# Own steps for the auxiliary work, pass 1 from query tile 3 down, and two PSUM banks each for the projections and for pass 1

## The chip, the cores and the metric

One NeuronCore of a Trainium2 chip runs the whole program. Its engines run their own instruction queues and meet only at semaphores: PE (TensorE, matmul), ACT (ScalarE), DVE (VectorE), POOL (GpSimd) and SP, whose queue issues the DMAs. The metric is device time of one execution in microseconds; for the kernel before it is 823.18 us, the median of three runs (822.27 to 826.36).

## What is computed

A transformer of two attention blocks, each followed by the same gated feed-forward block, on an input of 8 sequences of 512 rows of 128 values, all in fp32. Both attentions have 16 heads of 8 values and a causal mask; only the second turns its queries and keys (rope).

```
x = x + attn_a(layernorm(x));   x = x + ffn(layernorm(x))
x = x + attn_b(layernorm(x));   x = x + ffn(layernorm(x))

attn:  q, k, v = x @ Wq, x @ Wk, x @ Wv          (attn_b: q, k = rope(q), rope(k))
       probs = softmax(where(causal, q @ k.T * scale, -inf))
       out   = (probs @ v) @ Wo
ffn:   xr, xk = mu*x + (1-mu)*x_prev  (x_prev: the row before)
       out   = sigmoid(xr @ Wr) * (relu(xk @ Wk)**2 @ Wv)
```

## The kernel before

A **unit** is one sequence in one of the two layers: units 0 to 7 are the first layer, 8 to 15 the second. The program is a software pipeline that is written out in full: **body** u (-2 to 17) works on the scores of unit u, on the rest of the attention of u-1, on the output projection and feed-forward of u-2, and prepares u+1 and u+2. A body has four **slots** s, one for each group of four heads, and a slot has twelve **steps** i. Each engine has its own `body(u)` that walks slots and steps and issues what its tables put there, so the order on an engine is fixed by hand; waits are semaphores.

In step i of a slot PE runs unit i of **pass 1** for head group s (`pass1`, L333: scores of one query tile against the keys up to it, 48 rows of `aug`, into a ring of three PSUM banks `p1`) and unit i of **pass 2** for the group two slots earlier (`pass2`, L351: the same scores transposed, with the row maximum subtracted inside the matmul by three more rows, into a ring of three banks `p2`). `P1_LIST` and `P2_LIST` say which query or key tile and which heads unit i is; even heads lie on rows 0 to 63 of the array, odd heads on rows 64 to 127. DVE takes the row maximum of each unit of pass 1 (`row_max`, L616), which is all that pass 1 is for; POOL splits the maximum of a group in three bf16 parts (`split_max`, L768), PE transposes them (`max_t`), ACT copies them out, and SP writes them into `aug` (`put_max`, L290). Then pass 2 of the group may begin. ACT takes the exponential of each unit of pass 2 (`exps`, L485), POOL zeroes what the mask hides (`mask`, L786), and PE multiplies by v (`times_v`, L368, four tiles kt a slot, into the bank `pv`).

All else of PE goes through one PSUM bank, `shared`, in an order given by `ROUNDS` (L56; step, name, distance of the unit, part): `xn_t` (transposed layer norm), `qproj`, `kproj`, `vproj`, `max_t`, `onat` (attention output transposed back), `attn_t`, `oproj`, `fx_t`, `fk`, `fr`, `fv` (feed-forward). `bank_before` (L218) finds who used the bank before, and PE waits until that was taken out of it.

The layer norm runs through three engines: DVE sums (`stats`, `mean_var`), POOL makes the scale and the bias (`inv_std`, L805), ACT applies them (`normalise`, L549). Queries and keys are turned for every unit but unit 0: SP swaps halves by DMA (`swap`), DVE multiplies by the cosine table (`rotate_cos`), POOL by the sine table and adds (`rotate`); for the first layer the tables hold 1 and 0. The result is split in three bf16 parts (`cast_part` on ACT, `rest` on POOL), which SP sends to DRAM (`send_terms`) and fetches back into the layout of `aug` (`fetch_terms`).

## Time and profile before

| | us |
|---|---|
| median of three runs | 823.18 |
| the profiled execution, its own time | 821.57 |
| span in that profile | 819.6 |
| fill, until the first matmul of pass 1 | 44.7 |
| bodies 0 and 1 | 77.7 |
| bodies 2 to 14, together | 597.7 |
| body 15 | 39.8 |
| bodies 16 and 17, the drain | 59.7 |

PE is busy for 83% of the span, DVE 66%, ACT 67%, POOL 57%. A body of the steady part begins with the first step of slot 0 on PE. In the rows below a line such as `PE p L347 <- DVE rmax L628` says that PE, about to run a matmul of line 347 into `p`, waited for the DVE instruction of line 628 that writes `rmax`; `p` stands for `p1` and `p2` (numbers are left out of names), so line 347 is pass 1 and line 363 pass 2. A time in brackets is the idle time of that engine before the instruction.

### The profile page before, as it was taken

The page shows a single profiled execution, that of the slowest core. Times are in us where ns is not written, and L with a number is a line of the kernel's source. Part 1 is how long each engine was busy: PE and PEld are TensorE (multiplying, and loading weights), DVE is VectorE, ACT ScalarE, POOL GpSimd, SP SyncE. Part 2 cuts the span into 40 slices and gives each one's busy share as a digit, 9 for nine tenths or more (in the row PEclk, how much of TensorE's full clock was granted, in tenths as well). Part 3 has the DMA queues.
Part 4 walks back from the last instruction along what each step waited for, and adds up shares of the span by engine and source line. Part 5 has one row for each costly group of instructions (what it writes and reads, how often), then busy time and mean ns, then how long its engine had stood idle before and what let it go on. Part 6 is the DMA issues. An engine that isn't in the chain of part 4 may idle for free.

```text
span 819.6 us, 17146 instructions
## 1 busy us (share of the span) xinstructions
PE 679.3 (83%) x5440; PEld 291.6 (36%) x5440; DVE 543.9 (66%) x2446; ACT 547.0 (67%) x1185; POOL 466.9 (57%) x844
## 2 busy tenths in 40 slices
PE   2359798889898888889898888889898888989864
PEld 0113233434343333434343333434333333434233
DVE  3266777775868587676868587676768676777220
ACT  2326778676777677676777678676777777777711
POOL 3263856483857567483857567483856657444321
PEclk9999998999989899999999899999989998989885
DMA  6352323222232323222232323222232323110200
GB/s 189 98 140 67 119 71 113 65 63 78 67 118 67 98 67 116 62 58 88 67 117 67 98 66 118 61 59 86 67 117 67 98 66 108 51 41 23 79 13 13
DMA packets 53498, 66.06 MB, mean 81 GB/s; under 512 B 5280, under 2 KB 38944, under 8 KB 53280
## 3 DMA queue, kind: packets, MB, share of 16 engines
q1 hardware_dynamic: 53408, 64.97, 28.1%
q8 instruction: 43, 0.70, 0.4%
q14 instruction: 47, 0.39, 0.2%
HBM read 29.03 MB, written 27.26 MB: 69 GB/s over the span
## 4 chain that ended last, share of the span: by engine, by line
PE 60%; POOL 12%; DVE 8%; issue 8%; ACT 7%; DMA 2%; SPq 2%; POOLq 0%; ACTq 0%; DVEq 0%
PE pv L377 17%; PE p L347 10%; PE p L363 6%; PE shared L405 5%; PE shared L449 4%; PE shared L457 3%; DVE spill L628 3%; POOL rstd L813 2%; PE shared L436 2%; PE shared L416 2%; POOL probs L792 2%; PE shared L442 2%; PE shared L464 2%; ACT probs L496 2%; DVE bn L641 2%
## 5 line engine op out<-in xcount | busy, mean ns | idle before, releaser
L628 DVE CUSTOM_DVE_ANT_0 spill<-p,causal 128x128 bf16<-128x128 f32 (+3 forms) x1024 | 444.9, 485 | 175.0 <-PE p L347 171.9
L496 ACT ACTIVATE probs<-p 128x512 f32<-128x512 f32 (+2 forms) x768 | 373.5, 528 | 72.8 <-PE p L363 69.7
L792 POOL TENSOR_SCALAR_AFFINE_SELECT probs<-probs 128x512 f32<-128x512 f32 x256 | 165.8, 656 | 245.0 <-ACT probs L496 222.3
L347 PE MATMUL p<-aug 48*128 48x128 bf16 (+3 forms) x1024 | 244.2, 320 | 37.7 <-DVE rmax L628 28.4
L363 PE MATMUL p<-aug 51*128 51x512 bf16 (+3 forms) x1024 | 232.0, 317 | 12.5 <-ACT probs L496 10.1
L377 PE MATMUL pv<-probs,v_aug 128*32 128x512 f32 (+3 forms) x2048 | 209.4, 484 | 0.0
L347 PEld LDWEIGHTS p<-aug 48*128 48x128 bf16 x1024 | 72.6, 96 | 238.6 <-DVE rmax L628 134.4
L628 DVE DVE_READ_ACCUMULATOR2_ANT rmax<- 128x1 f32 x1024 | 84.5, 83 | 0.1
L363 PEld LDWEIGHTS p<-aug 51*128 51x128 bf16 x1024 | 69.5, 95 | 34.5 <-ACT probs L496 24.9
L377 PEld LDWEIGHTS pv<-probs,v_aug 128*32 128x32 f32 x2048 | 41.6, 111 | 60.6 <-issue 51.0
L557 ACT ACTIVATE xn<-x_mid,nbias,rstd 128x128 f32<-128x128 f32 x64 | 31.2, 493 | 35.4 <-POOL nbias L817 31.8
L405 PE MATMUL shared<-xn_t,w_all 128*128 128x512 f32 x64 | 41.3, 731 | 14.1 <-DVE gated L702 10.9
L519 ACT COPY qk<-shared 128x512 f32<-128x512 f32 x32 | 18.7, 585 | 44.9 <-PE shared L405 44.9
L416 PE MATMUL shared<-ident_b,nmax_p 128*12 128x128 bf16 x256 | 25.4, 223 | 23.8 <-ACT attn_t L533 16.7
L828 POOL TENSOR_TENSOR qk_rest<-qk_sw,rope 128x1024 f32<-128x1024 f32 x15 | 35.4, 2357 | 16.2 <-DMA qk_sw<-qk 16.2
L841 POOL TENSOR_TENSOR qk_rest<-qk_rot,parts 128x512 f32<-128x512 f32 x32 | 36.9, 1157 | 12.9 <-ACT parts L571 12.9
L529 ACT COPY nmax_t<-shared 12x512 bf16<-12x512 bf16 x64 | 36.1, 563 | 8.6 <-PE shared L416 8.6
L694 DVE TENSOR_TENSOR qk_rot<-qk,rope 128x512 f32<-128x512 f32 x32 | 22.1, 691 | 26.7 <-ACT qk L519 26.7
L557 ACT ACTIVATE xn<-x_sb,nbias,rstd 128x128 f32<-128x128 f32 x64 | 30.2, 484 | 10.1 <-POOL nbias L817 8.4
L843 POOL TENSOR_TENSOR parts<-qk_rest,parts 128x512 bf16<-128x512 f32 x32 | 37.0, 1157 | 0.0
L832 POOL TENSOR_TENSOR qk_rot<-qk_rot,qk_rest 128x1024 f32<-128x1024 f32 x15 | 35.4, 2359 | 2.2 <-POOL qk_rest L828 0.2
L457 PE MATMUL shared<-w_mix,fx 128*128 128x128 f32 x256 | 34.6, 291 | 0.8 <-ACT k_relu L542 0.7
(71 smaller groups left out, 698.0 us busy)
## 6 DMA issues: line engine op xcount, KB each, us to landing
aug<-terms SPq DMA_DIRECT2D x128, 192.0 KB, 3.8
terms<-parts SPq DMA_DIRECT2D x32, 384.0 KB, 3.2
terms<-parts SPq DMA_DIRECT2D x32, 256.0 KB, 3.2
qk_sw<-qk SPq DMA_DIRECT2D x30, 256.0 KB, 3.6
terms<-parts SPq DMA_DIRECT2D x32, 128.0 KB, 3.3
aug<-nmax_t SPq DMA_DIRECT2D x256, 3.0 KB
x_sb<-in_x SPq DMA_DIRECT2D x8, 256.0 KB, 5.7
out<-x_sb SPq DMA_DIRECT2D x8, 256.0 KB, 3.0
```

Of the source, the lines that this page charges most:

```text
L347: last = pe.matmul(out[:, n_, :], aug[row:row + TERM_ROWS, 0, pair, qt * P:(qt + 1) * P], aug[row:row + TERM_ROWS, 1, pair, 0:length], sta ...
L363: last = pe.matmul(p2[:, i % RING, m * width:(m + 1) * width], aug[row:row + AUG_ROWS, 1, pair, kt * P:(kt + 1) * P], aug[row:row + AUG_RO ...
L377: last = pe.matmul(pv[OW * j:OW * (j + 1), kt * P:SEQ], v_aug[:, kt, g // 2, g % 2, j, :], probs[g % 2][:, j, P_OFF[kt]:P_OFF[kt] + SEQ - ...
L405: last = pe.matmul(shared[:, :], weight(v, w), xn_t[v % 2][:, :], start=True, stop=True)
L416: last = pe.transpose(shared_b[0:4 * PARTS, tile_t(t)], nmax_p[:, t, :, :, :].rearrange("p a b k -> p (a b k)"), ident_b[:, :])
L457: last = pe.matmul(shared[:, tile_t(t)], fx[:, at:at + P], w_mix[:, 0, old, :], start=(old == 0), stop=(old == 1))
L496: act.activation(dst, src, ACT.Exp).then_inc(exp_done, 1)
L557: act.activation(xn[which][:, t * P:(t + 1) * P], x[:, t * P:(t + 1) * P], ACT.Identity, scale=rstd[which][:, t:t + 1], bias=nbias[which][ ...
L628: last = dve.tensor_tensor_reduce(out=spill[:, g % 2, GH * P * (qt * (qt + 1) // 2) + j * length:GH * P * (qt * (qt + 1) // 2) + (j + 1) * ...
L792: pool.affine_select(out=blk, in_=blk, compare_op=ALU.is_ge, fill=0.0, base=0, pattern=[[0, GH], [1, P]], channel_multiplier=-1).then_inc( ...
L841: pool.tensor_tensor(qk_rest[:, half], qk_rot[:, half], parts[:, 0, side, :], ALU.subtract).then_inc(rest0, 1)
L843: pool.tensor_tensor(parts[:, 2, side, :], qk_rest[:, half], parts[:, 1, side, :], ALU.subtract).then_inc(part2, 1)
```

## The change

The diff does several things at once.

- `P1_LIST` is turned round: query tile 3 (512 columns a matmul) comes first and tile 0 last. `p1` has two banks in place of three (`P1_RING`), counted through all groups; `p2` keeps three.
- `shared` has two banks, and the items of `ROUNDS` use them by turns (`bank_of`); `bank_before` looks back two items.
- `ROUNDS` and the steps of the auxiliary work on all engines are new: `times_v` moves from steps 2, 5, 8, 10 to 1, 4, 6, 9, `mask` to later steps, `oproj` to slot 0 step 10, `add_attn` and its `stats` to slot 1, `fr` to slot 2, `fx_t` and `fk` to steps 9 and 11 of slot 1, `vproj` to slot 0 of its own body, `rotate` to slot 0 and `rest` to slots 1 and 2, and the `stats` of a unit's first layer norm a slot earlier in the body before (`FIRST_BODY` is -3 for that).
- The layer norm is applied on POOL (`tensor_scalar`: subtract the mean, multiply by the scale); `nmean` and `nbias` go, and ACT no longer has a part in it.
- `v_nat` and `place_v` go: ACT copies `vproj` straight into `v_aug`, in two instructions, and `v_aug` holds two units.
- First-layer units aren't turned: ACT scales and copies `qproj` and `kproj` straight into `qk_rot`; no swap, no table products.
- SP sends the terms of the next unit (`send_terms`) just ahead of `put_max(u, 1)`, and swaps at the end of the body.

Two tables and SP's order, from the diff:

```diff
-P1_LIST = [(0, [0, 2]), (0, [1, 3]), (1, [0, 2]), (1, [1, 3])] + [(2, [j]) for j in range(4)] + [(3, [j]) for j in range(4)]
+P1_LIST = [(3, [j]) for j in range(4)] + [(2, [j]) for j in range(4)] + [(1, [0, 2]), (1, [1, 3]), (0, [0, 2]), (0, [1, 3])]
...
-    [(2, "attn_t", -2, 0), (4, "max_t", -1, 3), (5, "oproj", -2, 0)],
+    [(3, "vproj", 0, 0), (4, "max_t", -1, 3), (6, "attn_t", -2, 0), (10, "oproj", -2, 0)],
...
                 fetch_terms(u, 1)
                 put_max(u - 1, 3)
-                send_terms(u + 1)
                 fetch_terms(u, 2)
                 put_max(u, 0)
                 fetch_terms(u, 3)
+                send_terms(u + 1)
                 put_max(u, 1)
-                swap(u + 2)
                 fetch_terms(u + 1, 0)
                 put_max(u, 2)
+                swap(u + 2)
```

The new layer norm on POOL, the copies of `vproj` and the untouched first layer on ACT:

```diff
+                pool.tensor_scalar(xn[which][:, t * P:(t + 1) * P], x[:, t * P:(t + 1) * P], mv[which][:, t, 0:1],
+                                   rstd[which][:, t:t + 1], ALU.subtract, ALU.mult).then_inc(ln_done[which], 1)
...
+                    for side in range(2):
+                        last = act.copy(v_aug[:, v % 2, :, :, 2 * side, 0:DH], src[:, :, side, :, :])
...
+                    if turned(v):
+                        act.wait_ge(swap_in, turns(v) * 32)
...
+                    else:
...
+                        act.activation(qk_rot[:, half], room, ACT.Identity,
+                                       scale=1.0 if side else DH ** -0.5).then_inc(taken[name], 1)
```

**PE, from the last step of one slot into the next, before.** `p<-aug` of L347 is pass 1, of L363 pass 2; a step is one of each.

```order
L347 MATMUL p<-aug 128x512
L363 MATMUL p<-aug 128x128 x2
L347 MATMUL p<-aug 128x128 x2
L363 MATMUL p<-aug 128x512
L347 MATMUL p<-aug 128x128 x2
L363 MATMUL p<-aug 128x512
L347 MATMUL p<-aug 128x256 x2
L363 MATMUL p<-aug 128x512
L377 MATMUL pv<-probs,v_aug 32x512 x4
```

The same place after (L350 is pass 1, L366 pass 2, L382 the product with v):

```order
L350 MATMUL p<-aug 128x512
L366 MATMUL p<-aug 128x512
L350 MATMUL p<-aug 128x512
L366 MATMUL p<-aug 128x512
L382 MATMUL pv<-probs,v_aug 32x512 x4
L350 MATMUL p<-aug 128x512
L366 MATMUL p<-aug 128x512
L350 MATMUL p<-aug 128x512
L366 MATMUL p<-aug 128x512
L404 MATMUL shared<-ident,xn 128x128 x4
```

The small units of pass 1 now end a slot, beside the small units of pass 2, and the large ones begin it beside the large ones.

**DVE, slots 0 and 1 of a steady body, before:** the layer norm of the feed-forward (`x_mid` is the attention's sum, L628 the row maximum with its accumulator read).

```order
L628 ISA spill,rmax<-p,causal 128x384
L628 ISA rmax 128x1
L682 TENSOR_TENSOR x_mid<-shared,x_sb 128x512
L649 BN_AGGR mv<-bn 128x2 x4
L628 ISA spill,rmax<-p,causal 128x384
L628 ISA rmax 128x1
L641 BN_STATS bn<-x_mid 128x6 x2
L628 ISA spill,rmax<-p,causal 128x384
L628 ISA rmax 128x1
L641 BN_STATS bn<-x_mid 128x6 x2
L649 BN_AGGR mv<-bn 128x2 x4
L628 ISA spill,rmax<-p,causal 128x512
```

The same work after, now in slot 1 (L689 is the row maximum):

```order
L689 ISA spill,rmax<-p,causal 128x512
L689 ISA rmax 128x1
L689 ISA spill,rmax<-p,causal 128x512
L689 ISA rmax 128x1
L745 TENSOR_TENSOR x_mid<-shared,x_sb 128x512
L689 ISA spill,rmax<-p,causal 128x512
L689 ISA rmax 128x1
L704 BN_STATS bn<-x_mid 128x6 x4
L689 ISA spill,rmax<-p,causal 128x512
L689 ISA rmax 128x1
L712 BN_AGGR mv<-bn 128x2 x4
L689 ISA spill,rmax<-p,causal 128x384
```

The sum of the attention has moved from the middle of slot 0, right behind PE's output projection, to slot 1, and the four `stats` stand together.

**POOL, end of one body and the start of the next, second layer, before:** L828 and L832 turn queries and keys, L792 is the mask, the four rows into `nmax` are `split_max`.

```order
L828 TENSOR_TENSOR qk_rest<-qk_sw,rope 128x1024
L832 TENSOR_TENSOR qk_rot<-qk_rot,qk_rest 128x1024
L792 AFFINE_SELECT probs<-probs 128x4x128 x3
L766 CAST nmax_p<-rmax 128x16
L779 TENSOR_TENSOR nmax_r<-rmax,nmax_p 128x16
L766 CAST nmax_p<-nmax_r 128x16
L783 TENSOR_TENSOR nmax_p<-nmax_r,nmax_p 128x16
L766 COPY v_aug<-v_nat 128x4x4x8
```

After, slots 0 and 1 (L884 is the layer norm, L901 and L905 the turning, L864 the mask):

```order
L875 TENSOR_TENSOR rstd<-ve,mhalf 128x4
L884 TENSOR_SCALAR xn<-x_sb,mv,rstd 128x128 x4
L864 AFFINE_SELECT probs<-probs 128x4x128
L901 TENSOR_TENSOR qk_rest<-qk_sw,rope 128x1024
L905 TENSOR_TENSOR qk_rot<-qk_rot,qk_rest 128x1024
L864 AFFINE_SELECT probs<-probs 128x4x128
L838 CAST nmax_p<-rmax 128x16
L851 TENSOR_TENSOR nmax_r<-rmax,nmax_p 128x16
L838 CAST nmax_p<-nmax_r 128x16
L855 TENSOR_TENSOR nmax_p<-nmax_r,nmax_p 128x16
L864 AFFINE_SELECT probs<-probs 128x4x128
L873 TENSOR_TENSOR ve<-mv,eps_t 128x4
```

The turning now comes in slot 0, after the layer norm of the unit after next, and `split_max` of the body's first group stands behind it.

## Rows read from the trace of the kernel before

**Rows 1.** Stretch, length, busy us (count) of PE, PEld, DVE, ACT, POOL; clock; DMA.

```profile
0.00:44.70 44.70, 12.53 (x26) 5.23 (x27) 10.92 (x34) 11.04 (x20) 14.71 (x27) 1.00 0.52 149
44.70:122.40 77.70, 65.28 (x454) 23.13 (x456) 60.30 (x279) 48.34 (x104) 46.12 (x79) 0.96 0.34 93
122.40:720.10 597.70, 526.46 (x4415) 228.28 (x4416) 434.45 (x1967) 438.49 (x955) 374.13 (x674) 0.93 0.29 82
...
759.90:819.60 59.70, 38.13 (x235) 19.62 (x231) 8.57 (x30) 20.66 (x46) 14.93 (x26) 0.74 0.13 36
```

**Rows 2.** Waits of PE in three steady bodies (us in total, times, longest us).

```profile
PE p L347 <- DVE rmax L628: 5.3, 13, 0.7
PE shared L416 <- ACT attn_t L533: 3.7, 3, 1.2
PE shared L405 <- DVE gated L702: 2.7, 3, 0.9
PE shared L425 <- ACT o_t L504: 1.8, 3, 0.6
```

**Rows 3.** Timeline, all engines, end of slot 0: start, us, instruction, [idle before].

```profile
314.08 0.69 DVE L682 TENSOR_TENSOR x_mid<-shared,x_sb 128x512 f32<-128x512 f32 x1 [1.31 <-PE shared L436]
...
317.34 0.20 POOL L811 TENSOR_TENSOR ve<-mv,eps_t 128x4 f32<-128x4 f32 x1 [1.38 <-DVE mv L649]
...
317.69 0.69 DVE L628 CUSTOM_DVE_ANT_0 spill<-p,causal 128x512 bf16<-128x512 f32 x1
...
317.83 0.39 PE L347 MATMUL p<-aug 48*128 48x512 bf16 x1 [0.65 <-DVE rmax L628]
...
318.30 0.69 DVE L628 CUSTOM_DVE_ANT_0 spill<-p,causal 128x512 bf16<-128x512 f32 x1
```

**Rows 4.** Timeline of ACT, start of slot 1.

```profile
319.24 0.49 ACT L557 ACTIVATE xn<-x_mid,nbias,rstd 128x128 f32<-128x128 f32 x1 [1.96 <-POOL nbias L817]
```

**Rows 5.** Timeline of PE, slots 1 and 2 of the same body.

```profile
320.86 1.94 PE L377 MATMUL pv<-probs,v_aug 128*32 128x512 f32 x8
...
333.44 0.28 PE L347 MATMUL p<-aug 48*128 48x256 bf16 x1
333.45 0.39 PE L363 MATMUL p<-aug 51*128 51x512 bf16 x1
...
333.76 1.06 PE L377 MATMUL pv<-probs,v_aug 128*32 128x512 f32 x8
```

**Rows 6.** POOL by line: xcount | busy us, mean ns | idle before.

```profile
L792 POOL TENSOR_SCALAR_AFFINE_SELECT probs<-probs 128x512 f32<-128x512 f32 x256 | 165.8, 656 | 245.0 <-ACT probs L496 222.3 <-DVE rmax L628 20.7
L843 POOL TENSOR_TENSOR parts<-qk_rest,parts 128x512 bf16<-128x512 f32 x32 | 37.0, 1157 | 0.0
...
L828 POOL TENSOR_TENSOR qk_rest<-qk_sw,rope 128x1024 f32<-128x1024 f32 x15 | 35.4, 2357 | 16.2 <-DMA qk_sw<-qk 16.2
```

**Rows 7.** Timeline, all engines, the fill.

```profile
26.89 3.86 SPq L277 DMA_DIRECT2D terms<-parts  x6
...
37.88 1.20 SPq L263 DMA_DIRECT2D qk_sw<-qk  x2
...
39.17 2.61 SPq L287 DMA_DIRECT2D aug<-terms  x4
...
44.69 0.82 PE L347 MATMUL p<-aug 48*128 48x128 bf16 x6 [4.75 <-DMA aug<-terms]
```

**Rows 8.** DMA issues of the page: count, KB each, us from issue to landing.

```profile
terms<-parts SPq DMA_DIRECT2D x32, 128.0 KB, 3.3
```

**Rows 9.** Timeline of the SP queue, steady body.

```profile
320.39 3.87 SPq L277 DMA_DIRECT2D terms<-parts  x6
...
326.70 2.75 SPq L299 DMA_DIRECT2D aug<-nmax_t  x4
```

**Rows 10.** Waits of PE in the drain, 759.9 to 819.6 us.

```profile
PE shared L442 <- ACT xn L557: 5.8, 1, 5.8
...
PE shared L425 <- DVE attn L672: 1.0, 1, 1.0
```

More of the change, by code:

```diff
@@ L435, in shared_round @@
                     for t in range(TILES):
-                        last = pe.matmul(shared[:, tile_t(t)], attn_t[:, tile_t(t)], weight(v, 3), start=True, stop=True)
+                        last = pe.matmul(room[:, tile_t(t)], attn_t[:, tile_t(t)], weight(v, 3), start=True, stop=True)
                 elif name == "fx_t":
@@ L532, in take @@
                     act.wait_ge(made[name], due(act, v + 1))
-                    act.copy(attn_t[:, :], shared[:, :]).then_inc(taken[name], 1)
+                    act.copy(attn_t[:, :], room).then_inc(taken[name], 1)
                 elif name == "fx_t":
@@ L567, in cast_part @@
                     if turned(v):
-                        act.wait_ge(rope_done, due(act, v))
+                        act.wait_ge(rope_done, turns(v) + 1)
                     else:
-                        act.wait_ge(rope_c, 2)
+                        act.wait_ge(taken["kproj" if side else "qproj"], v + 1)
                     act.copy(parts[:, 0, side, :], qk_rot[:, half]).then_inc(part0, 1)
@@ L596, in _ @@
+                        if s == 3:
+                            if i == 4:
+                                take(u, "max_t", 2)
+                            if i == 10:
+                                take(u + 2, "kproj", 0)
             run(act, body)
@@ L681, in add_attn @@
                 dve.wait_ge(x_ready, due(dve, v + BATCH))
-                dve.tensor_tensor(x_mid[:, :], shared[:, :], x_at(v), ALU.add).then_inc(taken["oproj"], 1)
+                dve.tensor_tensor(x_mid[:, :], bank_of("oproj"), x_at(v), ALU.add).then_inc(taken["oproj"], 1)
             def rotate_cos(v, side):
-                if not active(v):
+                if not active(v) or not turned(v):
                     return
-                if isinstance(v, int) and v == 2:
+                if v == BATCH:
                     dve.wait_ge(rope_in, 16)
```

388 lines of the change are left out of this document (240 added, 148 removed).

## The prediction, made before the changed kernel ran

> **What bounds the kernel now.** I read the table of stretches first [rows 1]: 44.7 us before the first pass 1, 77.7 us for bodies 0 and 1, 597.7 us for the thirteen bodies 2 to 14, so 45.97 us a body, and 59.7 us of drain. In a steady body PE is busy for 526.46 / 13 = 40.5 us and idle for 5.5, DVE is busy for 33.4, ACT 33.7, POOL 28.8. PE is the bound, but not by its work alone: its granted clock is 0.93 on average, so for some 14% of the time it runs at 1.2 in place of 2.4 GHz. One product with v takes 1.94 us at the lower level and 1.06 at the higher [rows 5]. Were PE busy throughout, 0.07 x 46 = 3.2 us a body would go there.
>
> Next the waits of PE in three bodies [rows 2]: 1.8 us a body for the row maximum on DVE, 1.2 for the one shared bank until `attn_t` is taken from it, 0.9 for the same bank until `gated` is, 0.6 for `o_t`. The timeline shows how the first arises [rows 3]: DVE stands idle for 1.31 us before the attention sum, which is queued right behind PE's output projection. Then it does that sum and the layer norm's sums, and PE waits for row maxima (0.65 us in the row at 317.83). The layer norm then goes over POOL to ACT, which stands idle for 1.96 us [rows 4] with the exponentials queued behind. The lower clock follows in the same place [rows 5]. So end of slot 0 and start of slot 1 are the weak spot, and the shared bank the second.
>
> **The change part by part.** All sums are for the profiled execution, 821.57 us; the median of the runs, 823.18, is 1.6 us more, and I add that at the end.
>
> *Fill.* Before, SP sends the terms of unit 0 from 26.89 to 30.75, but fetches them only at 39.17, behind the swap of unit 1 (37.88), which waits for the projections of unit 1; the first pass 1 runs at 44.69, so 5.5 us after the fetch is issued [rows 7]. After, unit 1 isn't turned, nothing stands between send and fetch. I estimate the send to begin some 3.7 us earlier, at 23.2 (the shared bank no longer parts `qproj` and `kproj`, unit 0 needs no cosine product), it takes 3.86 us, its last piece lands 3.3 us after its issue [rows 8], so about 2.9 after the last of the issuing, then 5.5: about 35.5. Gain 9.2 us. Bounds: 5.5 (the swap alone, 39.17 against 30.75 + 2.9) to 11.
>
> *Bodies 0 and 1.* PE is idle for 12.4 of 77.7 us [rows 1]. In the first layer POOL loses both products of the turning, 2.36 us each [rows 6], and the fetches of group 2 no longer stand behind a send. I take 5 us of the 12.4, bounds 0 and 10.
>
> *Steady bodies, what goes.* With two banks used by turns an item waits for the one before the last, so the two bank waits go: 2.1 us. The copy of `o_t` is a step earlier and its transposes a step later: 0.6. `add_attn` is a whole slot step behind `oproj` and the layer norm is off ACT: the 1.8 us for row maxima in that place go, and I take 1.2 of the 3.2 us of clock, since a fall of the clock followed that idle place. Pass 1 and pass 2 on different halves of the array run side by side (333.44 and 333.45 [rows 5]), so a step costs the longer of the two. Before, eight steps of twelve have 512 columns on one side; after, six, and two have 256: 512 columns fewer a slot, 0.21 us at 2.4 GHz, 0.85 a body. Together 6.55 us a body.
>
> *What comes.* With a ring of two, unit i of pass 1 waits for the maximum of i-2. The maximum of a large unit takes 0.61 us, start to start (317.69 and 318.30 in [rows 3]); with 0.21 for the matmul and about 0.1 for each of two hand-overs (estimate) two steps of PE must last about 1.05 us. Nearly every pair holds a product with v or a projection; bare are steps 7 to 8, 8 to 9 and 11 to 0, short by about 0.65 a slot in all: 2.6 us a body, bounds 0 (PE is late anyway) and 6. `max_t` is now at step 4 in every slot, behind the product of kt 1, and what follows it, the copy, 2.75 us of issue [rows 9] and the landing, must end before the next slot: in slot 0 that is tight, and in slot 2 the 3.87 us of `send_terms` [rows 9] now stand ahead of `put_max(u, 1)`, as `rest` ends only in the first third of slot 2. 1.0 us a body, bounds 0 and 3. `fx_t` and `fk` have two small steps between them and depend on each other through a copy on ACT: 0.5. So 4.1 come, and a body without turning gains 2.45 us.
>
> *Turning, bodies 7 to 14.* Here POOL has the layer norm of u+2, then both products (2.36 us each [rows 6]) in slot 0, and behind them `split_max` of the next group and, on ACT, the cast that waits for the turned result with the exponentials queued behind it. By POOL's rows that ends some 2.5 to 3 us into slot 1, and `max_t` comes about 1.3 us late: these bodies gain 1.15 us. Bounds: 0 to 3 us of cost.
>
> *Layer norm on POOL.* No row shows a tensor-scalar of 128x128 on POOL. Nearest rows: the mask select, 656 ns for 512 columns, and a two-input subtract, 1157 ns for 512 [rows 6], a quarter of each 0.16 and 0.29. I take 0.29, as it has two scalar operands, so 1.2 us for four. Upper bound 0.58. ACT loses eight instructions of 0.49 us [rows 4], about 3.9 us a body, hidden, and gains a second copy for `v_aug`, hidden as well as long as PE is the later one.
>
> The Trainium skill, "GPSIMD Engine Reference", section Engine selection, speaks against this part: ordinary elementwise work belongs on VectorE, since GPSIMD is about twice as slow for two inputs, though roughly at line rate for one. Here one tensor goes in, so by that page of the Trainium skill the value above would stand; no row here shows which holds with two scalar operands.
>
> *Body 15 and drain.* 1 us for body 15. At the end nothing covers a chain: PE waits 5.8 us for the layer norm and 1.0 for the bank at `onat` [rows 10]. From the norm's chain two small steps on POOL (`nmean`, `nbias`) and a change of engine go, some 1.3 us of the 5.8; the bank wait at `onat` goes, and that between `fk` and `fr`, which is of the same kind: 3 us, bounds 0 and 5.
>
> *Sum.* 9.2 + 5 + 5 x 2.45 (bodies 2 to 6) + 8 x 1.15 (7 to 14) + 1 + 3 = 39.7. 821.57 - 39.7 = 781.9, and as a median 783.5.
>
> **The rivals.**
>
> *The waits mostly go.* If the bare steps cost nothing and the clock stays up, a body comes to 41.5 us. For it: PE would then be busy for some 37 of them, and DVE, ACT and POOL stay below 34. Against: four engines with fixed orders rarely fit so well. 13 x 4.5 + 18.2 = 76.7: 746.5.
>
> *POOL becomes the late engine.* A tile of the norm takes 0.58, so POOL is 1.2 us later at `fx_t` in slot 1 of every body, and `rest` and the sending behind it too. For it: no row of the operation, and POOL's queue from the norm to `rest` is the fullest stretch of the new order. 13 x 1.2 = 15.6 us less gain: 799. This is where that page of the Trainium skill would point if two scalars count as a second input.
>
> *Only the fill gains.* What the ring costs equals what goes: 821.57 - 18.2 = 803.4, as a median 805.
>
> *DVE becomes the bound, slower.* With one unit of pass 1 in hand DVE has 0.61 us of work while PE is away on a product (1.06 us) or a projection. DVE is busy for 33.4 of 46 us, so it has 12.6 to lose; the new order has 32 such insertions a body, and at over 0.39 us lost in each DVE paces the body. At 0.47, a body takes 48.5: 13 x 2.5 = 32.5 us lost against 18.2 gained, 837.5. For it: the ring shrinks just where the large units stand. Against: most insertions follow a unit whose maximum is still running, and three slots have little else on DVE.
>
> The Trainium skill, "TensorEngine Tiling (Array Packing)", section PSUM Bottleneck, warns of the same: packing the array makes matmuls faster, not the way out of PSUM. The rows agree so far that PE waits for DVE here.
>
> **How the numbers follow.** Forecast 783.5, in its own range 770 to 797: 0.50. Waits mostly go: 0.17. POOL late: 0.18. Only the fill: 0.08, of which 0.03 within 0.5%. Slower: 0.07. Half a per cent, 4.1 us, is about what a measurement of this kernel can tell from no change. So faster 0.90, same 0.03, slower 0.07. For 8 in 10 the range reaches to 752 below, which leaves out about 0.10 of the first rival, and to 813 above, which leaves out about 0.10 of the last two.
>
> **What would show it.** The first pass 1 at 34 to 37 us. A steady body of 43 to 44 us in bodies 2 to 6 and about a microsecond more in 7 to 14. In PE's waits no `gated` and no `attn_t` ahead of line 422, but more for `rmax`; some for `nmax_t` by DMA at pass 2; in the second layer `max_t` waiting for POOL. The granted clock above 0.93. POOL's tensor-scalar near 0.29 us. I would be wrong if waits for `rmax` come to over 6 us a body, or if the second layer's bodies are longer than before, or if bodies come to 42 us or less, since then the ring cost nothing.

## The result, and the profile after

The changed kernel takes 827.25 us (median; 825.73 to 829.89) beside 822.04 for the kernel before on the same chip: 1.0065 times as long, with a 95% interval of 1.0045 to 1.0084. It is slower, by little more than the half per cent that can be told from no change; the forecast was 783.5, in a range of 752 to 813. The profiled execution took 825.73 us, its span is 823.7.

The table of stretches, as in [rows 1], now with bodies 2 to 6 and bodies 7 to 14 in rows of their own (stretch, length, busy us and count of PE, PEld, DVE, ACT, POOL; clock; DMA share; GB/s):

```profile
0.00:36.30 36.30, 10.23 (x16) 3.60 (x16) 8.11 (x31) 7.00 (x11) 18.63 (x29) 1.00 0.57 169
36.30:114.60 78.30, 67.98 (x454) 21.59 (x454) 59.40 (x271) 46.52 (x97) 38.06 (x71) 0.93 0.26 79
114.60:340.40 225.80, 196.46 (x1704) 85.32 (x1702) 164.05 (x752) 157.92 (x335) 142.69 (x250) 0.95 0.24 72
340.40:725.20 384.80, 325.70 (x2717) 136.79 (x2717) 269.54 (x1207) 250.93 (x535) 265.08 (x410) 0.91 0.28 79
725.20:770.00 44.80, 38.10 (x332) 16.77 (x332) 31.35 (x141) 28.11 (x60) 19.88 (x40) 0.92 0.11 29
770.00:823.70 53.70, 34.25 (x232) 18.50 (x232) 7.58 (x32) 17.15 (x36) 19.80 (x29) 0.80 0.14 40
```

The same cut of the kernel before gives two rows for its bodies 2 to 6 and 7 to 14:

```profile
122.40:353.10 230.70, 203.01 (x1702) 87.99 (x1702) 168.01 (x761) 169.74 (x370) 145.23 (x261) 0.93 0.29 82
353.10:720.10 367.00, 323.45 (x2715) 140.29 (x2716) 266.44 (x1207) 268.75 (x585) 228.90 (x414) 0.93 0.29 81
```

| stretch | before | after | difference | forecast |
|---|---|---|---|---|
| fill | 44.7 | 36.3 | -8.4 | -9.2 |
| bodies 0 and 1 | 77.7 | 78.3 | +0.6 | -5 |
| bodies 2 to 6 | 230.7 | 225.8 | -4.9 | -12.3 |
| bodies 7 to 14 | 367.0 | 384.8 | +17.8 | -9.2 |
| body 15 | 39.8 | 44.8 | +5.0 | -1 |
| drain | 59.7 | 53.7 | -6.0 | -3 |
| sum | 819.6 | 823.7 | +4.1 | -39.7 |

So the fill came out near the forecast. The drain gained twice as much as forecast, but body 15 lost nearly all of that, so the two together gain 1.0 us where 4 were forecast. The loss sits in the steady bodies, above all in the second layer, whose bodies take 48.1 us in place of 45.9. To see where in a body, I take the start of every sixteenth row maximum on DVE (sixteen make a slot) and average the distances:

| mean us of slot | 0 | 1 | 2 | 3 | body |
|---|---|---|---|---|---|
| before, bodies 2 to 6 | 11.62 | 14.01 | 11.02 | 9.49 | 46.14 |
| after, bodies 2 to 6 | 9.67 | 14.56 | 11.28 | 9.66 | 45.17 |
| before, bodies 8 to 14 | 11.84 | 13.96 | 10.64 | 9.34 | 45.78 |
| after, bodies 8 to 14 | 10.27 | 16.88 | 11.19 | 9.62 | 47.96 |

Slot 0 lost 1.6 to 2 us. Slot 1, the weak spot of before, did not get shorter: it is 0.55 us longer in the first layer and 2.9 us longer in the second.

The waits of PE in three bodies of the first layer, which answer to [rows 2], then in three of the second (us in total, times, longest us):

```profile
PE p L350 <- DVE rmax L689: 10.6, 21, 0.7
PE shared L448 <- POOL xn L884: 5.0, 3, 1.7
...
PE p L350 <- DVE rmax L689: 10.3, 21, 0.7
PE shared L422 <- POOL nmax_p L855: 7.9, 3, 2.6
PE shared L448 <- POOL xn L884: 2.5, 3, 0.9
```

The waits for `attn_t`, `gated` and `o_t` are gone. Row maxima cost 3.5 us a body in place of 1.8, `fx_t` (L448) waits for the layer norm on POOL, and in the second layer `max_t` (L422) waits 2.6 us a body for POOL. The rows of the page for the operations concerned (count, busy us, mean ns, idle before); the first two are the new layer norm, of which [rows 6] had no row:

```profile
L884 POOL TENSOR_SCALAR xn<-x_sb,mv,rstd 128x128 f32<-128x128 f32 x64 | 53.8, 852 | 1.7
L884 POOL TENSOR_SCALAR xn<-x_mid,mv,rstd 128x128 f32<-128x128 f32 x64 | 50.2, 797 | 1.7
...
L455 PE MATMUL shared<-fx,w_mix 128*128 128x512 f32 x64 | 54.1, 994 | 4.4 <-ACT fx L590 4.4
```

A tile takes 0.80 to 0.85 us, not 0.29. And `fk` (L455), the item behind `fx_t`, is the same 64 matmuls as before, where its row was this:

```profile
L449 PE MATMUL shared<-fx,w_mix 128*128 128x512 f32 x64 | 33.5, 648 | 0.8 <-ACT fx L538 0.8
```

So it became 20.6 us longer without any work added. Slot 1 of body 4 shows why, on POOL, PE and ACT (start, us, instruction, [idle before]):

```profile
220.01 0.20 POOL L873 TENSOR_TENSOR ve<-mv,eps_t 128x4 f32<-128x4 f32 x1 [2.22 <-DVE mv L712]
...
221.43 3.14 POOL L884 TENSOR_SCALAR xn<-x_mid,mv,rstd 128x128 f32<-128x128 f32 x4
...
224.62 0.88 PE L448 MATMUL shared<-ident,xn 128*128 128x128 f32 x4 [1.67 <-POOL xn L884]
...
226.25 3.00 PE L455 MATMUL shared<-fx,w_mix 128*128 128x512 f32 x4 [0.21 <-ACT fx L590]
...
225.61 0.59 ACT L590 COPY fx<-shared 128x512 f32<-128x512 f32 x1 [3.02 <-PE shared L448]
```

And three stretches of this slot (columns as above; the number ahead of the DMA share is the granted clock):

```profile
215.60:222.50 6.90, 5.85 (x54) 2.01 (x54) 6.63 (x30) 6.29 (x14) 4.27 (x10) 1.00 0.22 59
222.50:226.20 3.70, 1.87 (x22) 0.98 (x20) 1.36 (x9) 0.68 (x3) 3.70 (x5) 0.83 0.01 2
226.20:229.30 3.10, 3.05 (x6) 1.25 (x8) 0.59 (x6) 2.16 (x5) 3.10 (x5) 0.66 0.52 132
```

Only POOL works through the 3.7 us from 222.5: PE is idle for half of them, and ACT stands for 3.02 us at its take of `fx_t` with the exponentials queued behind. Then `fk` runs with PE busy throughout, at a granted clock of 0.66 on average, so partly at 1.2 GHz; DVE has 0.59 us of work in those 3.1 us. In the second layer POOL is late earlier in the slot as well (body 7):

```profile
351.30 2.38 POOL L901 TENSOR_TENSOR qk_rest<-qk_sw,rope 128x1024 f32<-128x1024 f32 x1
353.85 2.36 POOL L905 TENSOR_TENSOR qk_rot<-qk_rot,qk_rest 128x1024 f32<-128x1024 f32 x1 [0.17 <-POOL qk_rest L901]
...
357.62 0.23 POOL L855 TENSOR_TENSOR nmax_p<-nmax_r,nmax_p 128x16 bf16<-128x16 f32 x1
...
357.90 0.49 PE L422 MATMUL shared<-ident_b,nmax_p 128*12 128x128 bf16 x4 [2.67 <-POOL nmax_p L855]
```

### The profile page after: what moved, and what is told of

Its sections match the earlier page's. It is cut to its first block, busy times and chain, and to the rows that moved or that the text cites. A ratio compares the mean times of both kernels' runs of the same rounds, so it can differ in the third digit from the quotient of the medians.

```text
span 823.7 us, 16851 instructions
## 1 busy us (share of the span) xinstructions
PE 672.7 (82%) x5440; PEld 282.6 (34%) x5440; DVE 540.0 (66%) x2427; ACT 507.6 (62%) x1073; POOL 504.1 (61%) x829
## 4 chain that ended last, share of the span: by engine, by line
PE 44%; DVE 23%; POOL 19%; issue 8%; ACT 3%; DMA 1%; SPq 1%; POOLq 0%; ACTq 0%; DVEq 0%
DVE spill L689 14%; PE pv L382 10%; PE p L350 10%; POOL xn L884 9%; PE shared L455 7%; PE shared L463 4%; POOL rstd L875 3%; PE shared L411 3%; POOL qk_rest L901 2%; PE shared L416 2%; DVE bn L704 2%; PE shared L470 2%; PE p L366 2%; PE shared L448 2%; POOL probs L864 2%
## 5 line engine op out<-in xcount | busy, mean ns | idle before, releaser
L689 DVE CUSTOM_DVE_ANT_0 spill<-p,causal 128x512 bf16<-128x512 f32 (+3 forms) x1024 | 451.7, 487 | 217.9 <-PE p L350 212.9
L350 PE MATMUL p<-aug 48*128 48x512 bf16 (+3 forms) x1024 | 254.8, 323 | 74.1 <-DVE rmax L689 58.2
L366 PE MATMUL p<-aug 51*128 51x512 bf16 (+3 forms) x1024 | 247.1, 319 | 2.4 <-ACT probs L536 1.6
L864 POOL TENSOR_SCALAR_AFFINE_SELECT probs<-probs 128x512 f32<-128x512 f32 x256 | 162.5, 639 | 140.4 <-ACT probs L536 140.4
L382 PE MATMUL pv<-probs,v_aug 128*32 128x512 f32 (+3 forms) x2048 | 196.9, 458 | 0.0
L350 PEld LDWEIGHTS p<-aug 48*128 48x128 bf16 x1024 | 71.2, 97 | 286.6 <-DVE rmax L689 222.1
L689 DVE DVE_READ_ACCUMULATOR2_ANT rmax<- 128x1 f32 x1024 | 85.1, 83 | 0.0
L366 PEld LDWEIGHTS p<-aug 51*128 51x128 bf16 x1024 | 69.8, 96 | 13.1 <-ACT probs L536 7.9
L382 PEld LDWEIGHTS pv<-probs,v_aug 128*32 128x32 f32 x2048 | 41.1, 109 | 65.4 <-issue 61.7
L455 PE MATMUL shared<-fx,w_mix 128*128 128x512 f32 x64 | 54.1, 994 | 4.4 <-ACT fx L590 4.4
L884 POOL TENSOR_SCALAR xn<-x_sb,mv,rstd 128x128 f32<-128x128 f32 x64 | 53.8, 852 | 1.7
L924 POOL TENSOR_TENSOR x_sb<-gated,x_mid 128x512 f32<-128x512 f32 x16 | 20.3, 1271 | 51.3 <-DVE gated L765 51.3
L884 POOL TENSOR_SCALAR xn<-x_mid,mv,rstd 128x128 f32<-128x128 f32 x64 | 50.2, 797 | 1.7
L581 ACT COPY nmax_t<-shared 12x512 bf16<-12x512 bf16 x64 | 36.3, 568 | 9.8 <-PE shared L422 9.7
L590 ACT COPY fx<-shared 128x512 f32<-128x512 f32 x16 | 9.4, 588 | 52.0 <-PE shared L448 52.0
L422 PE MATMUL shared<-ident_b,nmax_p 128*12 128x128 bf16 x256 | 25.7, 225 | 18.9 <-POOL nmax_p L855 18.9
L448 PE MATMUL shared<-ident,xn 128*128 128x128 f32 x64 | 16.2, 401 | 24.7 <-POOL xn L884 24.7
```

What stands on the lines that cost most here:

```text
L350: last = pe.matmul(out[:, n_, :], aug[row:row + TERM_ROWS, 0, pair, qt * P:(qt + 1) * P], aug[row:row + TERM_ROWS, 1, pair, 0:length], sta ...
L366: last = pe.matmul(p2[:, i % P2_RING, m * width:(m + 1) * width], aug[row:row + AUG_ROWS, 1, pair, kt * P:(kt + 1) * P], aug[row:row + AUG ...
L382: last = pe.matmul(pv[OW * j:OW * (j + 1), kt * P:SEQ], v_operand(v, kt, g, j), probs[g % 2][:, j, P_OFF[kt]:P_OFF[kt] + SEQ - kt * P], st ...
L455: last = pe.matmul(room, w_mix[:, 1, old, :], fx[:, 1 - old:1 - old + SEQ], start=(old == 0), stop=(old == 1))
L581: act.copy(nmax_t[:, :], room.bitcast(BF16)[0:4 * PARTS, 0:SEQ]).then_inc(taken[name], 1)
L689: last = dve.tensor_tensor_reduce(out=spill[:, g % 2, GH * P * (qt * (qt + 1) // 2) + j * length:GH * P * (qt * (qt + 1) // 2) + (j + 1) * ...
```

## The experiments

Three theories stood after the result. R: the ring of two banks for pass 1 takes back what the change was to bring. N: the layer norm on POOL makes slot 1 long. Q: in the second layer the order of POOL's queue does. The rival to N and Q is that slot 1 is long by its own chain `fx_t`, `fk`, wherever the norm runs.

**All of the norm on DVE.**

```
-            def normalise(v, which, x, t):                 # in POOL's part
-                pool.tensor_scalar(xn[which][...], x[...], mv[which][:, t, 0:1], rstd[which][:, t:t + 1], ...)
+                dve.tensor_scalar(xn[which][...], x[...], mv[which][:, t, 0:1], rstd[which][:, t:t + 1], ...)   # in DVE's
```

> The changed kernel with one thing moved: the layer norm is applied on DVE (four tensor-scalar instructions behind row maximum 7 of slot 1 and 9 of slot 0) in place of POOL; order and banks else as changed. In the changed kernel's trace a tile of the norm takes 0.80 to 0.85 us on POOL where 0.29 was forecast, and slot 1 lasts 14.6 us in bodies 2 to 6 and 16.9 in bodies 8 to 14 where 10.8 and 11.2 were reckoned. Theory N (the norm on POOL makes slot 1 long, since fx_t, split_max and the rest wait behind it): slot 1 falls by 2 to 3 us in every body and the time comes to about 785 to 795 us. Rival R (the ring of two for pass 1 does it): DVE gets 1.8 us more work a body, PE waits more for row maxima, and the time stays at 825 or rises to 840.

Measured: 853.8 us, 1.0366 (1.0333 to 1.0398) of before. Theory N's forecast failed, and the time is above rival R's 840 too. The waits of PE and one of the two new groups on DVE:

```profile
L350 PE MATMUL p<-aug 48*128 48x512 bf16 (+3 forms) x1024 | 261.1, 324 | 113.4 <-DVE rmax L689 96.0 <-DMA aug<-terms 9.0 <-ACT probs L536 0.3
L722 DVE TENSOR_SCALAR xn<-x_sb,mv,rstd 128x128 f32<-128x128 f32 x64 | 44.9, 762 | 3.0 <-POOL rstd L896 3.0
```

A tile takes 0.68 to 0.76 us on DVE on average (the last section has more on that), row maxima queue behind it, and with two banks PE waits for each: 96 us in place of 58. This run doesn't tell whether the norm is what makes slot 1 long, because it puts eight such tiles a body on the engine that paces pass 1. A smaller dose was needed (below).

**Ring of three, one shared bank, in the new order.**

```
-P1_RING, P2_RING = 2, 3
+P1_RING, P2_RING = 3, 3
-        shared = ps("shared", [P, 2, 512])
+        shared = ps("shared", [P, 1, 512])
...
-            return shared[:, order.index((name, k)) % 2, :]
+            return shared[:, 0, :]
...
-            for back in range(2, 3 * len(order), 2):
+            for back in range(1, 3 * len(order)):
```

> The changed kernel with the banks of the kernel before: three for pass 1, one for all the projections; order, norm on POOL and all else as changed. In the changed kernel PE waits 58.2 us for row maxima, before 28.4. Rival R (ring of two): those waits fall to about 28 us and the time by 15 to 25 us, to 802 to 812, less what the single bank costs. Theory N (norm on POOL): slot 1 stays at 14 to 17 us, the bank waits come back, and the time lies between 822 and 840 us.

Measured: 787.7 us, 0.957 (0.9533 to 0.9607). Waits of PE in the changed kernel, then in this version:

```profile
PE p L350 <- DVE rmax L689: 58.2, 124, 0.8
PE shared L448 <- POOL xn L884: 24.7, 16, 6.9
...
PE shared L448 <- POOL xn L884: 28.5, 16, 6.9
PE shared L422 <- ACT xn_t L554: 23.9, 8, 3.4
...
PE p L350 <- DVE rmax L689: 11.0, 27, 0.6
```

Row maxima fall from 58.2 to 11.0 us, and in the first layer slots 0, 2 and 3 fall to 8.3, 10.1 and 9.3; slot 1 stays at 14.5 there and rises to 17.5 in the second. R holds, with a larger gain than it forecast (802 to 812), and slot 1 is another matter.

**Its two halves apart: one shared bank, ring still of two.** The edits of the diff above without the first, that of `P1_RING`.

> The changed kernel with one bank for the small items in place of two (the other bank is left unused), pass 1 still on two. With the version that had one bank and a ring of three (787.7 us) this parts the two halves of the trade. Theory R (the ring alone makes up those 40 us; the second bank is worth next to nothing in the new order, since its items are three or more steps apart): 827 to 833. Rival S (the second bank is worth the 2.1 us a body that the prediction put on it, and the ring costs that much more): about 860.

Measured: 830.6 us, 1.0126 (1.0084 to 1.0168). Against the changed kernel the second shared bank is worth 0.6%, 5 us; against the run before it the ring is worth 5.6% of 822, 46 us (the two profiled executions, 832.2 and 791.1, are 41 apart). In the slots' averages that is 3.1 us a body in the first layer (45.18 against 42.12) and 1.8 in the second (47.98 against 46.18); the rest lies in bodies 0, 1 and 15 and behind them.

**The trade of banks alone, in the old order.** In the kernel before: `P1_RING` 2, `shared` two banks by turns, nothing else.

> The kernel before with the trade of banks alone: pass 1 gets two banks in place of three, the small items two in place of one, taken by turns; order, lists and layer norm stay. Theory R (a ring of two costs PE what a ring of three hides, some 40 us, in whatever order): the bank waits for attn_t and gated, 2.1 us a body or 34 in all, go, the ring's 40 or more come, so 822 plus 0 to 25, about 835; PE's waits for row maxima rise from 28 to over 60 us. Rival O (the ring of two hurts only in the new order, where DVE's extra work and pass 1's large units stand otherwise): waits for row maxima stay below 40 and the time falls to 795 to 810.

Measured: 841.5 us, 1.0255 (1.0211 to 1.0299).

```profile
PE p L351 <- DVE rmax L634: 97.1, 207, 1.1
```

The bank waits go and the waits for row maxima rise from 28.4 to 97.1 us. The trade by itself costs 21 us, near theory R's 835. In the new order the ring of two brings fewer waits (58.2 us), but the same trade costs more there, 40 us (787.7 to 827.3), for the second bank gives back only 5.

**The norm on POOL alone, and the tiles turned round alone, both in the kernel before.**

```
-                act.activation(xn[which][...], x[...], ACT.Identity, scale=rstd[...], bias=nbias[...])
+                pool.tensor_scalar(xn[which][...], x[...], mv[...], rstd[...], ALU.subtract, ALU.mult)
```

```
-P1_LIST = [(0, [0, 2]), (0, [1, 3]), (1, [0, 2]), (1, [1, 3])] + [(2, [j]) ...] + [(3, [j]) ...]
+P1_LIST = [(3, [j]) ...] + [(2, [j]) ...] + [(1, [0, 2]), (1, [1, 3]), (0, [0, 2]), (0, [1, 3])]
```

> The kernel before with one part of the change alone: the layer norm is applied on POOL, in the steps behind its inv_std, in place of ACT; nmean and nbias go. Theory N: a tile takes 0.8 us on POOL, so 6.4 us more a body there, fx_t comes 1.5 to 2 us later, and the time rises by 15 to 40 us, to 837 to 862. Rival R: ACT loses 3.9 us a body and POOL had 17 us a body free, so the time stays within 5 us of before or falls.

> The kernel before with one part of the change alone: pass 1 goes from query tile 3 down, with three banks as before. The step of the prediction: equal lengths beside each other save 0.85 us a body, so 11 to 14 us, to 808 to 811. Rival: PE does not pay for the unequal pairs, since it waits for the row maxima in those steps anyway: within 4 us of before.

Measured: 817.3 us, 0.9918 (0.9889 to 0.9947), and 819.6 us, 0.9968 (0.9938 to 0.9999). Theory N's forecast for the first (837 to 862) failed: in the old order the norm on POOL even gains 7 us, and slot 1 gets no longer (13.5 us in place of 14.0 in the first layer). PE hardly waits for it at `fx_t`, and 6.8 of the 9.2 us fall in the drain:

```profile
PE shared L437 <- POOL xn L801: 9.2, 3, 6.8
```

There seven steps lie between the second norm and `fx_t`, in the changed kernel three. So it isn't the operation by itself that costs, it is what waits behind it. Turning the tiles gains some 3 us (by the interval 0 to 5), not 11 to 14.

**Half of the second norm on DVE, with the ring of three.** Two of its four tiles, at step 7 of slot 1.

```
-                                normalise(u - 2, 1, x_mid, 2)      # POOL, slot 1
-                                normalise(u - 2, 1, x_mid, 3)
+                                for t in (2, 3):                   # DVE, slot 1, step 7
+                                    dve.tensor_scalar(xn[1][...], x_mid[...], mv[1][:, t, 0:1], rstd[1][:, t:t + 1], ...)
```

> The version with a ring of three and one bank (787.7 us), with tiles 2 and 3 of the second layer norm (the one ahead of fx_t) on DVE beside tiles 0 and 1 on POOL. Theory N (slot 1 is long because fx_t waits for four tiles of 0.8 us one behind the other on POOL): the wait of PE at fx_t falls from 28.5 us to under 12, slot 1 shortens by 1 to 1.6 us in every body, 765 to 772 us. Rival D (DVE is behind with row maxima and stats there, so its two tiles come no earlier than POOL's): the wait stays at 25 or more, 785 to 795 us.

Measured: 771.4 us, 0.939 (0.9325 to 0.9455). Slot 1 falls from 14.5 to 12.3 in the first layer; in the second it stays at 17.3, so with this ring something else sets its length there. That is theory N with a dose that DVE bears.

**The same in the changed kernel itself, ring of two.**

> The changed kernel (ring of two, two banks) with tiles 2 and 3 of the second layer norm on DVE beside tiles 0 and 1 on POOL, nothing else. Theory N (the norm's 3.1 us on POOL stand on the path also in the changed kernel itself): the wait at fx_t falls from 24.7 to below 15 us, and first-layer bodies shorten by 1 to 2 us as they did with a ring of three; the second layer, held by POOL's queue, hardly gains: 808 to 818 us. Rival D2 (with a ring of two DVE has no room for even two tiles): waits for row maxima rise from 58 to over 70, 822 us or more.

Measured: 797.2 us, 0.9703 (0.9678 to 0.9727), better than either theory said: 30 us for two tiles moved. Waits of PE in three first-layer bodies, two stretches of slot 1 of body 4, and its `fk`:

```profile
PE p L350 <- DVE rmax L689: 11.4, 23, 0.7
PE shared L448 <- POOL xn L890: 0.8, 3, 0.3
...
219.00:221.50 2.50, 1.92 (x24) 0.93 (x24) 2.41 (x15) 1.11 (x4) 2.50 (x4) 1.00 0.01 4
221.50:224.10 2.60, 2.48 (x12) 0.82 (x13) 0.58 (x7) 2.30 (x7) 2.60 (x4) 1.00 0.52 141
...
221.62 1.98 PE L455 MATMUL shared<-fx,w_mix 128*128 128x512 f32 x4 [0.24 <-ACT fx L590]
```

The wait at `fx_t` falls from 1.67 to 0.26 us a body, and the clock stays at 1.00 in these stretches, so `fk` takes 1.98 us in place of 3.00. The two together are 2.4 of the 2.6 us that a body gets shorter in the first layer (45.17 to 42.53). In the second layer a body gains 1.1 us (47.96 to 46.86): there `max_t` still waits 2.6 us in the same slot, and `fk` mostly stays slow. Over the kernel 6 of the 16 units have the four matmuls of `fk` at a mean of 618 ns, where 15 have it in the kernel before.

**The form of the instruction.** Ring of three; the second norm on POOL as two instructions over all four tiles.

```
-                pool.tensor_scalar(xn[1][tile], x_mid[tile], mv[1][:, t, 0:1], rstd[1][:, t:t + 1], ...)     # four times
+                pool.tensor_tensor(out, x, mean, ALU.subtract)     # mean, std: broadcast along the tile's 128 columns
+                pool.tensor_tensor(out, out, std, ALU.mult)
```

> The version with a ring of three and one bank (787.7 us), with the second layer norm on POOL as two instructions over all four tiles (subtract the mean, multiply by the inverse deviation, both as broadcast tensors) in place of four with two scalars per partition. Theory F (the form with two scalars is what is dear, 0.80 us for 128 columns where a two-input instruction takes 1.16 for 512): 2.3 us in place of 3.15, the wait at fx_t falls by some 0.8 us a body, 776 to 783 us. Rival H (a broadcast operand is as dear): 3 us or more, 786 to 795 us.

Measured: 766.8 us, 0.9333 (0.9299 to 0.9366).

```profile
L898 POOL TENSOR_TENSOR xn<-x_mid,mv 128x512 f32<-128x512 f32 x16 | 16.7, 1042 | 1.3
L900 POOL TENSOR_TENSOR xn<-xn,rstd 128x512 f32<-128x512 f32 x16 | 16.6, 1039 | 2.6 <-POOL xn L898 0.4
```

2.08 us in place of 3.15: POOL does the same arithmetic in two thirds of the time in the other form, and that gains 21 us, more than forecast. The run changes two things, the form and the size of a piece, but pieces of 128 columns are not dear by themselves. In the kernel before POOL copies as many columns in 288 ns:

```profile
L766 POOL COPY v_aug<-v_nat 128x128 f32<-128x128 f32 x64 | 18.5, 288 | 0.3 <-issue 0.2
```

So it is the form with two scalars per partition that is dear there. What one scalar would cost on POOL no run shows.

**POOL's queue in the second layer.** The first norm of a unit goes to slot 3 of the body before, the turning to steps 6 and 7 of slot 0; DVE's sums for that norm and its product with the cosine table move ahead with them (not in the excerpt). On the changed kernel, and on the version with ring of three and split norm.

```
                             if i == 6:                        # POOL, slot 0
                                 mask(u - 1, 1, 3)
+                                rotate(u + 1, 1)
                             if i == 7:
                                 mask(u - 1, 2, 0)
-                                inv_std(u + 2, 0)             # and first_normalise(u + 2, 0 to 3) at step 8
+                                rotate(u + 1, 2)
...
+                                inv_std(u + 3, 0)             # slot 3, step 6; first_normalise(u + 3, 0 to 3) at step 7
```

> The same new order of POOL's queue alone, on the changed kernel as it stands (ring of two, two banks, norm on POOL). Theory Q: max_t's wait of 18.9 us goes to below 4, slot 1 of bodies 8 to 14 falls from 16.9 to about 14.5, the length it has in the first layer, 800 to 812 us. Rival G (with a ring of two DVE takes it back: its sums now stand at the head of slot 3): waits for row maxima rise from 58 to over 75 us and the time stays within 820 to 835.

> The version with ring of three, one bank and the split norm (771.4 us), with POOL's queue in the second layer put in another order: the first layer norm of a unit goes from slot 0 to slot 3 of the body before, where POOL has little else, and the two products of the turning stand where it was, half a slot earlier. Theory Q (in the second layer slot 1 is 5 us longer, 17.3 against 12.3, because norm and turning stand in one row on POOL, 3.2 and 4.7 us, ahead of the row maxima's split and of the cast on ACT): max_t's wait of 23.6 us goes, slot 1 of bodies 8 to 14 falls to 12 to 13.5, 8 x 4 to 5 us, 730 to 742 us. Rival C (the turning's transfer and the lower clock set that length): slot 1 stays above 15.5, 757 us or more.

Measured: 811.4 us, 0.9862 (0.9809 to 0.9915), on the changed kernel; slot 1 of the second layer falls from 16.88 to 14.79, what it is in the first, and the wait of `max_t` is gone. Rival G shows in part: waits for row maxima rise from 58 to 66 us, and a body of the first layer gets 0.8 us longer (45.17 to 45.93). On the other version 729.1 us, 0.8851 (0.8797 to 0.8905), with bodies of 40.3 and 40.5 us in the two layers. Q holds. This fastest version still waits 18.9 us for the norm at `fx_t`, and a matmul of its `fk` takes 831 ns on average, so slot 1 is not free of waits. From the page of the last (engines; the granted clock in 40 slices):

```profile
PE 639.4 (88%) x5440; PEld 276.2 (38%) x5440; DVE 537.6 (74%) x2459; ACT 498.1 (68%) x1073; POOL 471.9 (65%) x797
...
PEclk9999999999999999999999999999999999999975
```

PE does the same work in 639 us that took 672.7 in the changed kernel.

**All of it but the banks.** Changed kernel, split norm, new order of POOL's queue.

> The changed kernel with the split norm and the new order of POOL's queue together; it differs from the fastest version so far (729 us) only in the banks: two for pass 1 and two for the small items, in place of three and one. Theory N with Q: what each gives is added, a body of 43 to 44.5 us in both layers, 780 to 792 us. The ring's price, against 729, would then be 50 to 60 us, more than the 43 it is in the changed order. Rival D2: 800 us or more.

Measured: 763.2 us, 0.9278 (0.9241 to 0.9314), below the forecast; clock 0.977. Split and order bring more together (7.9%) than the sum of each (3.6% and 2.0%), since either wait alone leaves the lower clock in slot 1: a matmul of `fk` takes 860 ns on average with the split alone, 1056 with the order alone, and 675 with both, when 14 of the 16 units are at 618. Against 729 the trade of banks costs 4.3%, 35 us or 2.2 us a body.

**The feed-forward chain later.** Ring of three; `fx_t` at slot 2 step 1, `fk`, `fr` behind it, `fv` in slot 3.

```
-    [(3, "xn_t", 2, 0), (4, "max_t", 0, 0), (9, "fx_t", -2, 0), (11, "fk", -2, 0)],
-    [(3, "fr", -2, 0), (4, "max_t", 0, 1), (8, "fv", -2, 0), (11, "qproj", 2, 0)],
+    [(3, "xn_t", 2, 0), (4, "max_t", 0, 0)],
+    [(1, "fx_t", -2, 0), (4, "max_t", 0, 1), (6, "fk", -2, 0), (8, "fr", -2, 0), (11, "qproj", 2, 0)],
```

> The version with a ring of three and one bank (787.7 us), with the feed-forward chain (fx_t, fk, fr, fv and what follows them) half a slot to a slot later: fx_t at step 1 of slot 2 in place of step 9 of slot 1. No work goes. Theory T (the changed order leaves the second layer norm too little time between the attention sum and fx_t, and PE, then ACT and DVE stand still behind it): the wait at fx_t goes nearly to nothing, slot 1 falls from 14.5 to 11 to 12.5 us in the first layer, some 2 to 3 us in every body, 740 to 760 us. Rival L (slot 1 is long by its own work at the lower clock, the wait only shows where the time would be spent anyway): less than 0.7 us a body, 777 to 790 us.

Measured: 805.4 us, 0.984 (0.9781 to 0.9899), some 18 us worse than without, outside both forecasts. In the first layer slot 1 fell to 8.2 us, as neither theory had it, and slot 2 rose to 17.6. The norm now had time, but what stands behind it on POOL had none (ACT, then POOL):

```profile
216.19 0.62 ACT L615 CAST parts<-qk_rest 128x512 bf16<-128x512 f32 x1 [3.76 <-POOL qk_rest L914]
...
211.91 3.13 POOL L884 TENSOR_SCALAR xn<-x_mid,mv,rstd 128x128 f32<-128x128 f32 x4
215.00 1.15 POOL L914 TENSOR_TENSOR qk_rest<-qk_rot,parts 128x512 f32<-128x512 f32 x1
```

**The remainders ahead of the norm, in that version; then with the new order of POOL's queue too.** `rest(u + 1, 0, 0)` and `rest(u + 1, 0, 1)` go ahead of `inv_std(u - 2, 1)`.

> The version with the feed-forward chain later (805.4 us), with POOL's two first remainders of the terms put ahead of the second layer norm in slot 1 in place of behind it. Theory B (that version was slow because ACT stood at its second cast for 3.8 us, till POOL had done the norm of 3.1 us and then the remainder, with the exponentials and so PE and DVE behind it): the waits of PE for exponentials, 28.6 us, fall below 6, slot 2 falls from 17.6 to 14 to 15 in the first layer, 755 to 780 us. Rival W (the chain in slot 2 itself, its products at the lower clock, fills that slot): slot 2 stays at 16.5 or more, above 790 us.

> The last two together: ring of three, one bank, feed-forward chain later, remainders ahead of the norm, and POOL's first norm in slot 3 and turning earlier; all of the second norm on POOL. If theories T and Q both hold and don't share their gain: a body of 39 to 41 us in both layers, 710 to 735 us. If they share one cause (POOL's queue, emptied once): no better than the version with the split norm and the new order, 735 to 750.

Measured: 801.4 us, 0.9747 (0.9693 to 0.9802), and 775.3 us, 0.9449 (0.9368 to 0.953). In the first the wait for exponentials went (28.6 to 0.3 us), as theory B said, but slot 2 fell only to 15.5 us in the first layer and the time lies where rival W had it. A body takes 42.45 us there, no less than the 42.12 with the chain in its old place. Now the mask stands behind the norm on POOL and the product with v behind the mask (15.5 us of waits in all), and the stretch runs at the lower clock: in the stretches of slot 2 of body 4

```profile
217.10:221.00 3.90, 2.65 (x12) 0.50 (x13) 1.42 (x6) 1.23 (x3) 3.90 (x6) 0.66 0.37 101
221.00:225.00 4.00, 4.00 (x24) 1.50 (x23) 1.79 (x6) 1.97 (x4) 3.30 (x8) 0.50 0.59 193
```

PE is at 0.50, that is 1.2 GHz throughout, for 4 us of full work. Theory T is refuted: more time for `fx_t` alone doesn't help while 3.1 us of norm stand in POOL's queue ahead of something else that PE waits for. The second came out above both its forecasts and 46 us behind the version with the chain in its old place and the norm split (729).

## Why the prediction was wrong, point by point

*The fill.* The first pass 1 runs at 36.33 (forecast 34 to 37), since the fetch follows the send without the swap between them:

```profile
26.26 3.85 SPq L280 DMA_DIRECT2D terms<-parts  x6
32.26 2.70 SPq L290 DMA_DIRECT2D aug<-terms  x6
...
36.33 0.61 PE L350 MATMUL p<-aug 48*128 48x512 bf16 x2 [8.82 <-DMA aug<-terms]
```

It answers to [rows 7]. The mechanism was right, but that the sum came out within a microsecond is luck. The send begins at 26.26, not at 23.2. The fetch follows its end after 2.15 us in place of 2.9, and the first pass 1 follows the fetch after 4.07 in place of 5.5.

*The drain.* It gained 6.0 against 3 forecast, a microsecond over the bound, but not by the terms named. PE's wait for the norm there grew from 5.8 to 6.9 us, where 1.3 should have gone, and the 1.0 at `onat` stayed. Of the three only the wait between `fk` and `fr` went (0.7). A wait of 2.5 us for exponentials went as well, which the prediction did not have.

*What goes.* The waits of [rows 2] for `attn_t`, `gated` and `o_t` went, as reckoned; but with one shared bank in the new order they hardly come back (5 us in 16 bodies), so the new order takes them away and not the second bank, to which the step put them. The equal lengths were taken at 0.85 us a body; turning the tiles alone gives some 3 us in 16 bodies, 0.2. The 1.2 us of clock did not come back at all: 0.920 over the span against 0.925.

*What comes.* The ring of two was taken at 2.6 us a body, which was near: it measured 3.1 in the first layer and 1.8 in the second in the changed order, and with slot 1 mended the whole trade of banks costs 2.4 and 1.9. `max_t` and `put_max` were taken at 1.0 and cost nothing in the first layer. Turning was taken at 1.3 in bodies 7 to 14 and measured 2.3 (47.96 to 45.69 us a body), by the mechanism told there: norm and both products ahead of `split_max`.

*Where it failed.* The step is the layer norm on POOL: 0.29 us a tile, bounded by 0.58 from above. It measured 0.80 to 0.85, so four take 3.14 and not 1.2 us. The bound was the error: I divided a row for 512 columns by four, which is only right where the time goes with the columns, and where two scalars per partition cost no more than a second input. Neither holds: even the select, 656 ns for 512 columns, took 292 for 128 in the fill of before, and two scalars take 0.80. The rival on POOL had the right place and mechanism, with too small a price (1.2 us a body), and it left out a cost as large as the wait: that PE, once idle there, runs the next item at the lower clock. Over the kernel the waits at `fx_t` grew by 18.9 us (5.8 to 24.7) and `fk` by 20.6. Two tiles taken off that chain bring 30 us; had the tile been as I took it, the chain would have been 2.0 us shorter, and they took off 1.4 of wait. With 797 the forecast's range would have held the time. No run has a tile of 0.29 on POOL. Behind the norm, the rest of the miss is the second layer's queue (about 8 us more than taken), bodies 0, 1 and 15 (11.6), the clock and the equal lengths (1.2 and 0.65 us a body), less the 1.0 for `max_t` that did not come. These shares overlap, as the norm's holds part of the clock's, and are not shown to add up to the miss of 43.8 us.

The one outcome that had a slower kernel, DVE as the bound, did not come: DVE is busy for 33.7 of 48.1 us in the second layer's bodies.

The Trainium skill, "GPSIMD Engine Reference", section Engine selection, has one-input work on GPSIMD roughly at line rate; the trace disagrees for this form, 797 ns for 128 columns where DVE takes 333 undisturbed, and with its warning against ordinary elementwise work there it agrees.

*Bodies 0, 1 and 15.* Forecast -5 and -1, measured +0.6 and +5.0. In bodies 0 and 1 the waits for row maxima rose from 1.9 to 7.5 us, in body 15 from 2.2 to 4.4, and 1.7 for the norm came on top there. The former is the ring's price, which I had put into the steady bodies only: with one shared bank, bodies 0 and 1 take 80.6 us with the ring of two and 74.4 with three.

*What would show it.* Of the three conditions named for being wrong, row maxima over 6 us a body did not come (3.5), nor did bodies of 42 us or less; longer bodies in the second layer did.

## What to carry to other kernels

Before a step moves to another engine, look for a row of that very form and size: a quarter of the time for four times the columns is no upper bound. Ask what stands behind the moved step in its new queue, and who waits for that; a wait of 1.4 us ahead of a long product cost nearly twice its length here, because the product then ran at the lower clock. And take banks from a ring only where the rows show the ring idle: here the third bank of pass 1 was worth 41 to 46 us and the second bank of the small items 5, and the new order with the banks left as they were, the norm split and POOL's queue rearranged takes 729 us, 11% less than before.
